# Moving a block's loads from SyncE's queue to GpSimd's in the second layer of a graph network

**Profiler page.** How to read it: one execution, slowest core, us unless ns; L and a number is a source line. 1 busy time by engine, 2 the same in 40 slices (tenths; PEclk the granted TensorE clock), 3 DMA queues, 4 the chain that set the end, 5 groups by cost and what they waited for, 6 DMA issues and landing times.

```text
span 882.7 us, 21208 instructions
## 1 busy us (share of the span) xinstructions
PE 722.2 (82%) x5170; PEld 431.4 (49%) x5171; DVE 736.8 (83%) x1659; ACT 681.1 (77%) x1148; POOL 35.2 (4%) x57
## 2 busy tenths in 40 slices
PE   1549999999999999946178878989887978989792
PEld 1526555555555555526145545545444544545451
DVE  5589999999999999996087978778787978779796
ACT  2279999999999999825087878678777867868770
POOL 2140000000000000102000000000000000000002
PEclk9999999999999999988579999999989999999997
DMA  3256767667766767515436465554646565565653
GB/s 114 69 175 231 247 225 241 237 223 243 239 222 227 251 230 231 191 48 159 126 105 179 138 181 152 152 159 136 182 114 181 134 167 152 138 178 139 176 141 94
DMA packets 97835, 152.88 MB, mean 173 GB/s; under 512 B 21016, under 2 KB 86749, under 8 KB 97810
## 3 DMA queue, kind: packets, MB, share of 16 engines
q1 hardware_dynamic: 95970, 146.96, 55.1%
q0 software_dynamic: 1840, 5.63, 2.3%
HBM read 93.33 MB, written 48.64 MB: 161 GB/s over the span
## 4 chain that ended last, share of the span: by engine, by line
PE 27%; DMA 10%; SPq 9%; DVE 7%; issue 5%; ACT 1%; ACTq 0%; DVEq 0%
PE ps L1281 20%; DMA hoh<-one_hots_kept 8%; PE ps L1270 5%; SPq L513 2%; SPq L502 2%; PE ps L1342 1%; SPq L526 1%; SPq L524 1%; DVE vst L1132 1%; DVE yq L1136 1%; DMA message_parts<-reg 1%; DVE reg L1167 1%; DVE vst L1054 1%; DMA raw<-in_edge_dram 1%; SPq L520 1%
## 5 line engine op out<-in xcount | busy, mean ns | idle before, releaser
L1281 PE MATMUL ps<-hoh,vst 125*128 125x392 f16 x3300 | 590.5, 335 | 71.7 <-DMA hoh<-one_hots_kept 51.4
L1281 PEld LDWEIGHTS ps<-hoh,vst 125*128 125x128 f16 x3300 | 313.4, 99 | 318.9 <-DMA hoh<-one_hots_kept 59.4
L742 ACT ACTIVATE habs<-iota_hi,nodes 125x392 f32<-125x392 f16 x594 | 343.4, 632 | 14.8 <-DVE nodes L1036 13.6
L752 ACT ACTIVATE hoh<-habs 125x784 f16<-125x784 f32 (+1 forms) x330 | 262.9, 797 | 22.1 <-PE ps L1281 22.1
L1048 DVE TENSOR_SCALAR hoh<-iota_hi,nodes 125x392 f16<-125x392 f16 x726 | 196.0, 317 | 3.5 <-ACT gparts L729 3.5
L1054 DVE TENSOR_TENSOR vst<-gparts,nodes 125x1280 f16<-125x1280 f16 x165 | 135.3, 820 | 0.0
L1054 DVE TENSOR_TENSOR vst<-mpart,nodes 125x1280 f16<-125x1280 f16 x165 | 135.0, 818 | 0.0
L1167 DVE TENSOR_TENSOR reg<-ps,reg 125x960 f32<-125x960 f32 x66 | 65.3, 990 | 80.8 <-ACT reg L765 80.2
L1270 PE MATMUL ps<-ywin,est 59*128 x825 | 76.4, 223 | 25.2 <-issue 25.1
L765 ACT COPY reg<-ps 125x960 f32<-125x960 f32 x66 | 53.6, 812 | 40.6 <-PE ps L1270 40.0
L1270 PEld LDWEIGHTS ps<-ywin,est 59*128 59x128 f16 x825 | 57.8, 94 | 55.3 <-issue 47.2
(11 more groups left out here) (174 smaller groups left out, 281.9 us busy)
## 6 DMA issues: line engine op xcount, KB each, us to landing
one_hots_kept<-hoh SPq DMA_DIRECT2D x165, 196.0 KB, 3.9
hoh<-one_hots_kept SPq DMA_DIRECT2D x165, 196.0 KB, 5.4
reg<-dst_scratch SPq DMA_DIRECT2D x35, 781.2 KB, 4.2
est<-eparts SPq DMA_DIRECT2D x105, 97.7 KB, 3.3
nodes<-nodes_kept SPq DMA_DIRECT2D x35, 212.5 KB, 3.7
raw<-in_edge_dram SPq DMA_DIRECT2D x36, 195.3 KB, 4.0
nodes_kept<-nodes SPq DMA_DIRECT2D x33, 212.5 KB, 4.3
efr<-in_edge_dram SPq DMA_DIRECT2D x35, 195.3 KB
```

What stands on the lines that cost most here:

```text
L742: ins = nc.scalar.activation(habs[:, c, a, :], iota_hi[:], ACT.Abs, bias=hi8[:, i, t:t + 1], scale=-1.0)
L752: nc.scalar.activation(hoh[:, k, first:first + m, :], habs[:, c, 0:m, :], ACT.Relu, bias=1.0, scale=-1.0).then_inc(z.hoh_act, 1)
L1281: ins = nc.tensor.matmul(acc, vst[:, k, a, g, :], hoh[:, k, a, :], start=False, stop=False, skip_group_check=True)
```

**Old kernel.**

| what | before |
| --- | --- |
| time, median of 3 runs | 886.45 us (885.65 to 886.49) |
| the profiled execution: time, span | 884.49 us, 882.7 us |
| 600 to 700 us of the span: PE, DVE, ACT busy | 87.04, 82.00, 79.78 us |
| the same stretch: GpSimd busy, granted clock of TensorE | 0.00 us, 0.97 of full speed |
| 600 to 700 us: instructions of PE (75 make a block) | 585 |
| the first layer ends, the second layer's blocks run | about 370 us, about 433 to 865 us |

**Reference program.**

```python
# layer 0
messages = jnp.einsum('eu,ev,uvw->ew', x[row], x[col], W_tp)
x = _layernorm(x + zeros.at[row].add(messages) @ weight.T + bias)
# layer 1
bond_mats = (bond_features @ kernel + bias).reshape(E, d, d)
neigh = atom_features[pair_indices[:, 1]]
msgs = jnp.einsum('eij,ej->ei', bond_mats, neigh)
x = _layernorm(x + segment_sum(msgs, pair_indices[:, 0]))
```

**Modification.** In the second layer, the functions that load raw features, split features, masks, table rows and nodes are moved from the SyncE program to the GpSimd program, with the same transfers and the same waits. SyncE's step of a block is now its five loads of kept one-hots. GpSimd's step has the rest, in another order: masks, table rows, nodes, split features, raw features. A new semaphore, `s_freed`, tells GpSimd when the first layer's buffers are free, and when the ones, patterns and high table rows have landed.

```diff
 (SyncE)
             def first1(r):
-                ... waits for offsets and masks
-                for i in range(2):
-                    load_masks(i, r * NB + i, i)
-                    load_table(i, i)
+                pass
 
             def step1(b, n, u, i, j, left):
-                z = L[1]
-                if i == 0:
-                    load_edges(n + 2, 2, u)
-                    load_raw(j + 1 if left >= U else 0, u + 1)
-                if i == 2:
-                    load_edges(n + 2, 1, u + 1)
-                if left >= 2:
-                    load_masks(b + 2, n + 2, (i + 2) % U)
-                    load_table(b + 2, (i + 2) % U)
                 for k in range(NK):
                     load_kept(b, n, k)
-                if i == 1:
-                    load_edges(n + 2, 0, u + 1)
-                load_nodes(b + 2 if left >= 2 else 1 - left, n + 2, (i + 2) % U)
 ...
-            load_raw(0, 0)
-            for i in range(2):
-                load_nodes(i, i, i)
+            sp.sem_inc(s_freed, 1)
             move_offsets(1)
-            for i in range(2):
-                load_edges(i, i, 0)
 ...
 (GpSimd; load_raw, load_edges, load_masks, load_table, load_nodes as they were on SyncE)
+            def load_nodes(b, n, i):
+                z = L[1]
+                pool.wait_ge(z.v_ready, block_chunks_free(n))
+                pool.wait_ge(z.hoh_act, block_chunks_free(n))
+                pool.sem_inc(s_pool_waits, 1)
+                nc.gpsimd.dma_start(nodes[:, i, :], nodes_d[bass.ds(b, 1), :, :].rearrange("o p n -> (o p) n")
+                             ).then_inc(z.nodes_in[i], 16)
+            pool.wait_ge(s_freed, 1)
+            load_raw(0, 0)
+            for i in range(2):
+                load_nodes(i, i, i)
 ...
+            for i in range(2):
+                load_edges(i, i, 0)
+            pool.wait_ge(s_freed, 2)
+            pool.wait_ge(s_ytabl, (C // 2 + 1) * 16)
             pool.wait_ge(s_ready1, 1)
 ...
+            def step1(b, n, u, i, j, left):
+                if left >= 2:
+                    load_masks(b + 2, n + 2, (i + 2) % U)
+                    load_table(b + 2, (i + 2) % U)
+                load_nodes(b + 2 if left >= 2 else 1 - left, n + 2, (i + 2) % U)
+                load_edges(n + 2, (i + 2) % U, u if i == 0 else u + 1)
+                if i == 0:
+                    load_raw(j + 1 if left >= U else 0, u + 1)
+
             n = passes(pool, L[1])
             with pool.Fori(0, n) as r:
+                first1(r)
+                each_block(pool, r, step1)
```

More of the change, by code:

```diff
@@ L265, in bass_gnn_resnorm_two_layers @@
         s_mv, s_onesd, s_ones, s_pat, s_pats = sem("s_mv"), sem("s_onesd"), sem("s_ones"), sem("s_pat"), sem("s_pats")
-        s_kept, s_loads = sem("s_kept"), sem("s_loads")
+        s_kept, s_loads, s_freed = sem("s_kept"), sem("s_loads"), sem("s_freed")
         s_y, s_out = sem("s_y"), sem("s_out")
@@ L495, in _ @@
             sp.wait_ge(s_ypad, 16)
-            def load_raw(j, u):
-                z = L[1]
[L499 to L535, removed]
             def load_kept(b, n, k):
@@ L545, in first1 @@
             def first1(r):
[L546 to L550, removed]
-                for i in range(2):
-                    load_masks(i, r * NB + i, i)
-                    load_table(i, i)
-            def step1(b, n, u, i, j, left):
-                z = L[1]
-                if i == 0:
-                    load_edges(n + 2, 2, u)
-                    load_raw(j + 1 if left >= U else 0, u + 1)
-                if i == 2:
-                    load_edges(n + 2, 1, u + 1)
-                if left >= 2:
-                    load_masks(b + 2, n + 2, (i + 2) % U)
-                    load_table(b + 2, (i + 2) % U)
+                pass
+            def step1(b, n, u, i, j, left):
                 for k in range(NK):
                     load_kept(b, n, k)
-                if i == 1:
-                    load_edges(n + 2, 0, u + 1)
-                load_nodes(b + 2 if left >= 2 else 1 - left, n + 2, (i + 2) % U)
             def move_offsets(count):
@@ L601, in _ @@
             sp.wait_ge(s_ytabh, (C // 2 + 1) * 16)
-            sp.wait_ge(s_ytabl, (C // 2 + 1) * 16)
+            sp.sem_inc(s_freed, 1)
             sp.wait_ge(s_ready1, 1)
@@ L605, in _ @@
             cnt = passes(sp, L[1])
[L606 to L612, removed]
             sp.wait_ge(L[1].offs_in, cnt * 16 + 16)
@@ L679, in _, with load_raw, load_edges, load_masks @@
             nc.gpsimd.partition_all_reduce(emx[:, 1:2], emx[:, 0:1], 128, ABSMAX).then_inc(s_ema, 1)
+            def load_raw(j, u):
+                z = L[1]
+                pool.wait_ge(z.e_low, u + 1)
+                pool.sem_inc(s_pool_waits, 1)
+                for i in range(U):
+                    nc.gpsimd.dma_start(raw[:, i, :],
+                                 edge_T.rearrange("c (b k n) -> b c k n", b=NB, k=FK)[bass.ds(j * U + i, 1), :, :, :]
+                                 .rearrange("o c k n -> (o c) k n")).then_inc(z.raw_in, 16)
+            def load_edges(n, i, v):
+                z = L[1]
+                pool.wait_ge(z.p_ready, n * NG + NG)
+                pool.sem_inc(s_pool_waits, 1)
+                pool.wait_ge(z.e_low, v + 2)
+                pool.sem_inc(s_pool_waits, 1)
+                for at, part in ((0, 0), (C, 0), (2 * C + 2, 1)):
+                    nc.gpsimd.dma_start(est[at:at + C, i, 0:BE].rearrange("c (k n) -> c k n", k=FK), eparts[:, part, i, :]
+                                 ).then_inc(z.edge_in[i], 16)
+            def load_masks(b, n, i):
+                z = L[1]
+                pool.wait_ge(z.p_ready, n * NG + NG)
+                pool.sem_inc(s_pool_waits, 1)
+                nc.gpsimd.dma_start(est[3 * C + 2:NR, i, 0:BE], mask_d[:, bass.ds(b * BE, BE)]).then_inc(z.mask_in[i], 16)
+            def load_table(b, i):
+                z = L[1]
+                row = pool.value_load(offs[0:1, bass.ds(b * OW + OW - 4, 1)], min_val=0, max_val=NP * POS)
+                for at, rows in ((0, 2 * C + 2), (2 * C + 2, C)):
+                    nc.gpsimd.dma_start(ywin[at:at + rows, i, 0:WP, :], ytab_d[0:rows, bass.ds(row, WP), :]
+                                 ).then_inc(z.win_in[i], 16)
+            def load_nodes(b, n, i):
+                z = L[1]
+                pool.wait_ge(z.v_ready, block_chunks_free(n))
+                pool.wait_ge(z.hoh_act, block_chunks_free(n))
+                pool.sem_inc(s_pool_waits, 1)
+                nc.gpsimd.dma_start(nodes[:, i, :], nodes_d[bass.ds(b, 1), :, :].rearrange("o p n -> (o p) n")
[4 more added lines that the diff above has]
+                load_nodes(i, i, i)
             pool.wait_ge(L[0].acc_ready, 1)
@@ L688, in _, with first1 @@
                                     ytab[:, row:row + rows, :, :].rearrange("p k n c -> p k (n c)")).then_inc(s_ytabl, 16)
+            for i in range(2):
+                load_edges(i, i, 0)
+            pool.wait_ge(s_freed, 2)
+            pool.wait_ge(s_ytabl, (C // 2 + 1) * 16)
             pool.wait_ge(s_ready1, 1)
+            def first1(r):
+                z = L[1]
+                pool.wait_ge(z.offs_in, r * 16 + 16)
+                pool.sem_inc(s_pool_waits, 1)
+                pool.wait_ge(z.mask_out, r * 144 + 144)
+                pool.sem_inc(s_pool_waits, 1)
+                for i in range(2):
+                    load_masks(i, r * NB + i, i)
+                    load_table(i, i)
+            def step1(b, n, u, i, j, left):
[6 more added lines that the diff above has]
+                    load_raw(j + 1 if left >= U else 0, u + 1)
             n = passes(pool, L[1])
             with pool.Fori(0, n) as r:
+                first1(r)
+                each_block(pool, r, step1)
                 pool.wait_ge(L[1].p_ready, r * GR * NJ + (GR * NJ + GR))
@@ L697, in _ @@
             pool.sem_inc(s_pool_waits, 1)
+            pool.wait_ge(L[1].raw_in, n * (NJ * 48) + 48)
+            pool.sem_inc(s_pool_waits, 1)
+            for i in range(2):
+                pool.wait_ge(L[1].edge_in[i], n * (NJ * 48) + 48)
+                pool.sem_inc(s_pool_waits, 1)
+                pool.wait_ge(L[1].nodes_in[i], n * (NJ * 16) + 16)
+                pool.sem_inc(s_pool_waits, 1)
         @block.scalar
```

**After the run.** Slower: a run takes 2.9% more time than it did.

The changed kernel took 910.66 us (median of 4 runs, 910.23 to 911.66), the kernel before 886.05 us (median of 4): a ratio of 1.0286, with a 95% interval of 1.0263 to 1.031. The profiled execution has a span of 909.1 us against 882.7 us.

What follows compares the result with a forecast made beforehand. VectorE's 31.5 us of work, 5 to 6 us idle and about 1 us of gaps make 37 to 38 us per three blocks against 38.6: near 11 us gained in eleven rounds, so 875 us (851 to 895).

Steps and rivals of the forecast that it cites:

- TensorE's waits for kept one-hots would nearly all go (43.4 us): Second layer, 490 to 870 us: with SyncE left to one-hots, nearly all 43.4 us of TensorE's idle time could go.
- One reading behind it: SyncE starts at 626.49 us on a block's first wait, issues ten other loads; one-hots begin only at 635.56.
- the features would come late, through just this chain: GpSimd's raw load stands last, behind the node load waiting for VectorE's spread; split features some 10 us after that spread.
- VectorE would stand idle 5 to 6 us per round: Per three blocks: features some 10 us after the spread, VectorE with only about 4 us of work, idle 5 to 6.
- VectorE's work and small gaps of 31.5 + 1 us per round: Second layer, per three blocks: 31.5 us of VectorE's work, from 82.0 us per 100 us before, and about 1 us of gaps.
- The way to a slower kernel that was named: GpSimd takes 1 us or more per issue, features come 3 us later still, VectorE's idle grows to 9 us: 900 us.

Runs made afterwards that it cites:

- the two with them on SyncE: The kernel before, and one execution of it with the first block's edge and raw loads moved behind SyncE's one-hots and node load: 990.0 us.

**Why the prediction was wrong.**

The forecast was 875 us, and faster; measured were 910.66 us. The main cause of the slowdown is the place of the feature loads in GpSimd's list: behind the node load, which waits until VectorE has spread the block before. VectorE then stands idle 7.9 us in each round of three blocks until ScalarE has split the features, where it stood 1.2 us before. With the edge and raw loads moved ahead of the node load, and nothing else, the kernel took 874.28 us, below the kernel before.

- **That TensorE's waits for kept one-hots would nearly all go (43.4 us): right.** TensorE has none left between 490 and 890 us. One reading behind it was off: 626.49 us was taken for a block's first wait, but there SyncE issues the last one-hot load of the block before, which had waited for a scatter until 626.27 us, and the ten other issues begin at 627.17 us; the sum doesn't use this. A round without the wait for the split went from 38.6 - 1.2 = 37.4 us to 40.9 - 7.9 = 33.0 us, or, from unrounded values, 45 us less in ten rounds.
- **That the features would come late, through just this chain: right.** The chain of waits after the change has the node, edge and raw issues, the landing, and both splits in this order.
- **That VectorE would stand idle 5 to 6 us per round: this is the step that failed.** It measured 7.9 us, 67 us more in ten rounds than before, so that more was lost than the 45 us won. The estimate of the time from the spread of the block before to VectorE's split added seven issues of 0.53 us, a landing of 4.2 us and a split of 1.9 us to about 10 us. In one round of the trace it is 11.7 us: 0.8 us from the spread's end to the start of the first issue (put at nothing in the estimate), 4.0 us for the seven issues (the raw issues start 0.69 us apart; 0.53 us is only the part shown as busy), 5.05 us of landing and 1.9 us of split. So each of three terms was too small, and together they make 2 us. VectorE's 4 us of work in that time were right (4.1 us).
- **VectorE's work and small gaps of 31.5 + 1 us per round: nearly right** (33.0 us: 31.3 us of work, 312.6 us in the ten rounds, and 1.7 us of gaps). So 31.5 + 1 + 5.5 = 38.0 us was foreseen where 33.0 + 7.9 = 40.9 us came, and a gain of 1 us against the 38.6 us of a round turned into a loss of 2.2. The gain was thin: 33.0 us with the 5.5 us of wait would have made 38.5 us, as good as no gain.
- **The end: not foreseen.** From the last issue of an output store to the end are 4.3 us more, which with the 22.5 us in the rounds make up the loss.
- **The way to a slower kernel that was named named the right kind of wait, with the wrong cause and price.** It took issues of 1 us or more to make VectorE stand idle 9 us, and put the time at 900 us. Such issues were not needed: 0.69 us from start to start, with the two other terms, made 7.9 us. And by the forecast's own sum 9 us of wait make 31.5 + 1 + 9 = 41.5 us a round, some 918 us for eleven rounds, and not 900.

That the wait carries the outcome shows in the three kernels with the loads on GpSimd. Only their order differs, and what is left of a round without the wait is nearly the same. VectorE's work in the ten rounds is the same too, 312.5 to 312.8 us, while TensorE's granted clock was 0.92, 0.93 and 0.96 of full speed in the order of the table, so the clock does not set this rest:

| order in GpSimd's list | wait for the split, us | round, us | round less wait, us |
| --- | --- | --- | --- |
| the change: nodes, edges, raw | 7.9 | 40.9 | 33.0 |
| raw, nodes, edges | 6.1 | 38.9 | 32.8 |
| edges, raw, nodes | 3.8 | 37.0 | 33.2 |

GpSimd's queue has a part in the 3.8 us that stay in the last line, by its length (thirteen issues between two node waits) and by a landing of 6.0 us; how much of it would go with another division of the loads was not tried, nor whether the one-hot loads beside them lengthen that landing.

The Trainium skill, "DMA: Bandwidth & Descriptors", section "Issuing engines are not separate DMA queues", says that transfers of all issuing engines run on the same 16 DMA engines and interleave, so that a second issuer saves only time of issue. The trace agrees on the time of issue: ten issues that ran from 627.17 to 635.22 us ahead of the one-hots on SyncE are gone from that queue, and the 43.4 us of waits for one-hots with them. On the sharing of the engines it settles nothing: in the rounds the raw loads' median landing rose from 4.1 us on SyncE to 4.9 us on GpSimd, while that of the kept one-hots, with the other loads off their queue, fell from 5.4 to 3.0 us. The same page's "Anatomy of one DMA — SWDGE (gpsimd) path" gives 2.0 us and bytes / 436e3 for a transfer issued by GpSimd, which by an estimate makes 2.5 us for a raw load of 195.3 KB; after the change the shortest landing of these loads was 3.6 us, beside other transfers, and the measurement decides.

**What to carry to other kernels.**

When a queue that serves in order is split in two, write down for each load which wait stands ahead of it in its new list, and who waits for the load at the other end. A load that feeds a chain of engines belongs ahead of one that waits for the newest result: the same loads in another order made 36 us here. And price a list of issues by the distance of their starts, not by the busy time of one.

**What the runs showed of the hardware that was not expected.**

- The three kernels with the raw, edge, mask, table and node loads on GpSimd have 7.4 to 7.9 us between the last issue of an output store and the end of the span (881.4 to 888.8, 863.4 to 871.3, 901.4 to 909.1); the two with them on SyncE have 3.3 and 3.4 us (984.9 to 988.2, 879.3 to 882.7). No instruction or transfer of the trace fills the difference, and its cause stays open.
- GpSimd's issues were not always the slower ones: three raw issues started 0.69 us apart on GpSimd and 0.83 us apart on SyncE in the kernel before. For node and mask loads it was the other way: a node issue took 0.58 us on GpSimd against 0.33 us on SyncE (medians), a mask issue 0.53 against 0.32 us.
- TensorE's granted clock was 0.97 of full speed on the mean between 600 and 700 us before and 0.90 after the change. After the idle stretch of 5.8 us that ended at 655.40 us, 20 matmuls took 6.05 us, with 0.50 granted up to 658.50 us, the lower of the two levels (1.2 GHz); 20 matmuls that followed others without a pause, from 638.94 us, took 3.49 us at the upper one (2.4 GHz).
